# Output projection of a 64-head attention from two half-precision parts, its value bias folded into the output bias

### What is the reference?

```python
def proj(x, W, bias):
    y = (x @ W.T + bias).reshape(b, s, H, dk, M)
    return jnp.transpose(y, (0, 2, 1, 3, 4))
qh, kh, vh = proj(q, Wq, bq), proj(k, Wk, bk), proj(v, Wv, bv)
def interfere(x):
    return x + 0.1 * amp[0] * jnp.einsum('bhsdi,hij->bhsdj', x, interference)
qh, kh, vh = interfere(qh), interfere(kh), interfere(vh)
scores = jnp.einsum('bhqdm,bhkdm->bhqkm', qh, kh) / math.sqrt(dk)
weights = jax.nn.softmax(scores, axis=3)
out = jnp.einsum('bhqkm,bhkdm->bhqdm', weights, vh)
out = jnp.transpose(out, (0, 2, 1, 3, 4)).reshape(b, s, dm)
return out @ Wo.T + bo
```

### Which lines change?

The output weights are loaded into a buffer of an earlier layer, scaled, and split in a high and a low half-precision part; the attention's output is split likewise in every round, and each projection is twelve half-precision products in place of four in single precision. The value bias goes once through the output weights and is added to the output bias, so the values are copied without a bias, those of the first batch element by VectorE and those of the second by ScalarE. The loads of the f3 weights, which overwrite the buffer of the output weights, wait for the low part. The value scale is no longer put on the output in each round but in the sum with the residual.

```diff
--- before.py
+++ after.py
...
-                sp.wait_ge(sem("w_lo"), 6)
-                sp.dma_start(wo[:], a["wo3"].rearrange("(k p) n -> p k n", p=P)).then_inc(sem("ld_w3"), 16)
...
+                sp.wait_ge(sem("x0_sel"), TILES)
+                sp.dma_start(bo, a["bo3"].partition_broadcast(P)).then_inc(sem("ld_bo"), 16)
+                sp.wait_ge(sem("f1_out"), NPAIR)
+                sp.dma_start(wo32, a["wo3"].rearrange("(k p) n -> p k n", p=P)).then_inc(sem("ld_bo"), 16)
...
                 sp.wait_ge(sem("f2_biased"), TILES)
+                sp.wait_ge(sem("w3_lo"), KD + 1)
...
-                    pool.wait_ge(sem("w3_max"), 3 * KD + 2)
+                    pool.wait_ge(sem("w3_max"), 3 * KD + 3)
...
+                dve.wait_ge(sem("ld_bo"), 32)
+                nc.vector.tensor_reduce(w3s[:, 0, 2:3], wo32.rearrange("p k n -> p (k n)"), AX.X, ALU.max,
+                                        apply_absolute_value=True).then_inc(sem("w3_max"), 1)
...
                 def v_rows(t, par, bank=7):
 
                     dve.wait_ge(sem("x3_v"), t + 1)
-                    for b in range(BT):
-                        rows_b = slice(b * C, (b + 1) * C)
-                        src = ps[rows_b, bank, :].rearrange("p (s u h d) -> p s u h d", s=H3, u=2, h=2)
-                        off = bv[rows_b, :].rearrange("p (s u h d) -> p s u h d", s=H3, u=2, h=2)
-                        for hd in range(2):
-                            dst = vz[hd * C:(hd + 1) * C, par, b].rearrange("p s (e w) -> p s e w", e=3)
-                            nc.vector.tensor_tensor(dst[:, :, 0:3:2, DK3 * hd:DK3 * (hd + 1)], src[:, :, :, hd, :],
-                                                    off[:, :, :, hd, :], ALU.add).then_inc(sem("x3_vz"), 1)
+                    rows_b = slice(0, C)
+                    src = ps[rows_b, bank, :].rearrange("p (s u h d) -> p s u h d", s=H3, u=2, h=2)
+                    for hd in range(2):
+                        dst = vz[hd * C:(hd + 1) * C, par, 0].rearrange("p s (e w) -> p s e w", e=3)
+                        nc.vector.tensor_copy(dst[:, :, 0:3:2, DK3 * hd:DK3 * (hd + 1)], src[:, :, :, hd, :]).then_inc(
+                            sem("x3_vz"), 1)
 
                 def out_norm(rr, r, par):
 
                     so = sem("o_steps")
                     dve.wait_ge(sem("x3_pv"), rr + 1)
                     nc.vector.reciprocal(rden, den).then_inc(so, 1)
-                    dve.wait_ge(so, 2 * rr + 1)
-                    nc.vector.scalar_tensor_tensor(oT[:, par, r, :], num, inv_kv, rden, ALU.mult,
-                                                   ALU.mult).then_inc(so, 1)
+                    dve.wait_ge(so, O_STEPS * rr + 1)
+                    nc.vector.scalar_tensor_tensor(rden, num, O_SCALE, rden, ALU.mult, ALU.mult).then_inc(so, 1)
+                    dve.wait_ge(so, O_STEPS * rr + 2)
+                    nc.vector.tensor_copy(oT16[:, par, 0, r, :], rden).then_inc(so, 1)
+                    dve.wait_ge(so, O_STEPS * rr + 3)
+                    nc.vector.tensor_tensor(oT16[:, par, 1, r, :], rden, oT16[:, par, 0, r, :], ALU.subtract).then_inc(
+                        so, 1)
 
                 def finish(t):
                     dve.wait_ge(sem("x3_wo"), t + 1)
                     dve.wait_ge(sem("x3_biased"), t + 1)
-                    nc.vector.tensor_tensor(x[:, t, :], x[:, t, :], bk(7), ALU.add).then_inc(sem("x3_x"), 1)
+                    nc.vector.scalar_tensor_tensor(x[:, t, :], bk(7), inv_o, x[:, t, :], ALU.mult,
+                                                   ALU.add).then_inc(sem("x3_x"), 1)
...
-                    if i == 4:
-                        dve.wait_ge(sem("fold_out"), 14)
-                        nc.vector.tensor_scalar(bv, bv, s_kv, None, ALU.mult).then_inc(sem("x3_bv"), 1)
+                    if i == 3:
+                        dve.wait_ge(sem("fold_mm"), 15)
+                        nc.vector.tensor_tensor(bo, bo, bk(5), ALU.add).then_inc(sem("fold_out"), 1)
...
-                dve.wait_ge(sem("x3_bv"), 1)
                 dve.wait_ge(sem("zeros3"), 1)
                 v_rows(0, 0, 1)
                 q_cols(0, 0, 2)
                 norm(1)
+                dve.wait_ge(sem("w3_hi"), KD + 1)
+                nc.vector.scalar_tensor_tensor(wo16[:, 1], wo32, s_wo, wo16[:, 0], ALU.mult, ALU.subtract).then_inc(
+                    sem("w3_lo"), 1)
...
+                nc.scalar.activation(wo16[:, 0], wo32, ACT.Copy, scale=s_wo).then_inc(sem("w3_hi"), 1)
+
+                def v_half(t, par, bank=7):
+
+                    act.wait_ge(sem("x3_v"), t + 1)
+                    rows_b = slice(C, 2 * C)
+                    src = ps[rows_b, bank, :].rearrange("p (s u h d) -> p s u h d", s=H3, u=2, h=2)
+                    for hd in range(2):
+                        dst = vz[hd * C:(hd + 1) * C, par, 1].rearrange("p s (e w) -> p s e w", e=3)
+                        nc.scalar.activation(dst[:, :, 0:3:2, DK3 * hd:DK3 * (hd + 1)], src[:, :, :, hd, :],
+                                             ACT.Copy).then_inc(sem("x3_vz"), 1)
+                act.wait_ge(sem("zeros3"), 1)
+                v_half(0, 0, 1)
...
-                            if last:
+                            if not last:
+                                v_half(t + 1, 1 - par)
+                            else:
                                 up_half(up16_0, 0)
                         elif inside(t + 2):
...
+                        if ph == "f2" and i == 3:
+                            pe.wait_ge(sem("fold_out"), 15)
...
+                        if ph == "f2" and i == 2:
+                            fold(14)
...
+                    elif n == 14:
+                        pe.wait_ge(sem("fold_out"), 14)
+                        pe.wait_ge(sem("ld_bo"), 32)
+                        for c in range(KD):
+                            last = nc.tensor.matmul(bk(5), bvT[:, c, :], wo32[:, c, :], start=c == 0, stop=c == KD - 1)
...
-                def project(lhs, w, done, between=None):
+                def project(o16, done, between=None):
 
                     for k in range(KD):
                         if k == KD // 2 and between is not None:
                             between()
-                        last = nc.tensor.matmul(bk(7), lhs[:, k, :], w[:, k, :], start=k == 0, stop=k == KD - 1)
+                        for hw_, ho in PASSES:
+                            last = nc.tensor.matmul(bk(7), o16[:, ho, k, :], wo16[:, hw_, k, :],
+                                                    start=k == 0 and hw_ + ho == 0, stop=k == KD - 1 and hw_ == 1)
                     last.then_inc(sem(done), 1)
...
-                    after(pe, sem("o_steps"), 2 * rr)
+                    if rr > 0:
+                        pe.wait_ge(sem("o_steps"), O_STEPS * (rr - 1) + 2)
...
-                            pe.wait_ge(sem("o_steps"), 2 * ROUNDS * t)
-                            project(oT[:, nxt], wo, "x3_wo", between)
+                            pe.wait_ge(sem("o_steps"), O_STEPS * ROUNDS * t)
+                            pe.wait_ge(sem("w3_lo"), KD + 1)
+                            project(oT16[:, nxt], "x3_wo", between)
...
```

More of the change, by code:

```diff
@@ L36 @@
 W_SCALE = 16384.0
-WORK = 13200
+O_SCALE = 2.0 ** -19
+WORK = 13180
 W_HEAD = 3072
@@ L65, in xattn_ffn_program @@
         w16 = wx[:, 0:3 * KD * D].bitcast(F16).rearrange("p (w k h n) -> p w k h n", w=3, k=KD, h=2)
-        w3s = sb("w3s", [P, 12, 2], F32)
+        w3s = sb("w3s", [P, 12, 3], F32)
         bT = sb("bT", [P, 2, KD], F32)
@@ L129, in xattn_ffn_program @@
         LATE = (3 * FC - LATE_FC) * D
-        bv = wide[:, LATE:LATE + D]
+        bvT = wide[:, LATE:LATE + D].rearrange("p (c n) -> p c n", c=KD)
         bo = wide[:, LATE + D:LATE + 2 * D]
@@ L136, in xattn_ffn_program @@
         inv_kv = w3s[:, 9, 0:1]
-        s_kv = w3s[:, 9, 1:2]
+        s_wo = w3s[:, 7, 2:3]
+        inv_o = w3s[:, 9, 2:3]
         def hold(dve):
@@ L286, in xattn_ffn_program @@
             ag2 = spare[:, 2 * (D + 2):2 * (D + 2) + KD * HC["f2"]]
-            wk3 = own([P, 3, 2])
+            wk3 = own([P, 3, 3])
             row_sq = own([P, TILES])
             w3max = own([P, 3 * KD])
+            WO_STAGE = KD * (D + HC["f0"])
+            wo32 = wide[:, WO_STAGE:WO_STAGE + KD * D].rearrange("p (k n) -> p k n", k=KD)
+            wo16 = wo[:].rearrange("p k n -> p (k n)").bitcast(F16).rearrange("p (h k n) -> p h k n", h=2, k=KD)
             emap = s1([P, E0, NR1])
@@ L345, in xattn_ffn_program @@
             vz = region(W_VZ, W_OT)([P, 2, BT, H3 * VZ]).rearrange("p r b (s w) -> p r b s w", w=VZ)
-            oT = region(W_OT, W_OWN)([P, 2, KD, P])
+            oT16 = region(W_OT, W_OWN)([P, 2, 2, KD, P], F16)
+            O_STEPS = 4
             rden = hwT[:, 0, :]
@@ L493, in _ @@
                 sp.dma_start(ones[:], a["c_ones"]).then_inc(sem("ld_x3_const"), 16)
-                sp.wait_ge(sem("x0_sel"), TILES)
```

(38 more changed lines are left out.)

### What does the profiler show before the change?

The page is one execution under the profiler, slowest core; times in us unless marked ns, Lnnn a source line. Parts: engine busy times, 40 slices in busy tenths (PEclk is TensorE's granted clock), DMA queues, the critical chain, the costliest instruction groups (busy, mean ns, idle before and its releaser), DMA issues.

```text
span 1263.0 us, 27058 instructions
## 1 busy us (share of the span) xinstructions
PE 1141.2 (90%) x10442; PEld 699.6 (55%) x10442; DVE 811.5 (64%) x1441; ACT 521.0 (41%) x1126; POOL 439.3 (35%) x944
## 2 busy tenths in 40 slices
PE   8498997987997769987999999999979999999997
PEld 2143554765555545565766666666645555555554
DVE  3787773565656665776888888888863353543634
ACT  3864356885456844632322243334462111111110
POOL 0368576234442354944344355444430000000000
PEclk9699998998999989998999999999999999999999
DMA  9600000335002400081000000000000000000000
GB/s 346 178 0 1 1 1 15 114 114 189 1 1 92 145 25 1 1 338 32 10 11 19 10 11 11 19 10 2 28 2 1 1 34 1 15 19 0 34 1 35
DMA packets 31713, 58.94 MB, mean 47 GB/s; under 512 B 4432, under 2 KB 7632, under 8 KB 31504
## 3 DMA queue, kind: packets, MB, share of 16 engines
q1 hardware_dynamic: 31600, 57.35, 13.7%
HBM read 53.14 MB, written 4.19 MB: 45 GB/s over the span
## 4 chain that ended last, share of the span: by engine, by line
PE 61%; DVE 21%; ACT 9%; issue 5%; DMA 3%; POOL 0%; DVEq 0%; SPq 0%; ACTq 0%; POOLq 0%
PE ps L1613 10%; PE ps L1932 7%; PE ps L1917 7%; PE ps L1918 7%; PE ps L1771 5%; PE ps L1755 4%; PE ps L1640 3%; PE ps L1803 3%; DVE work L1105 3%; PE ps L1595 2%; PE ps L220 2%; DMA work<-in_ctxT 2%; DVE work L1164 2%; DVE work L1168 2%; PE ps L1795 2%
## 5 line engine op out<-in xcount | busy, mean ns | idle before, releaser
L1613 PE MATMUL ps<-wide,work 128*128 128x512 f16 (+3 forms) x1152 | 167.9, 305 | 2.4 <-DVE work L816 2.4
L145 POOL TENSOR_TENSOR held<-ln_const 1x1 f32<-1x1 f32 x304 | 63.6, 209 | 297.4 <-ACT scratch L160 276.5
L1226 DVE SCALAR_TENSOR_TENSOR wx<-ps,work,wx 128x512 f32<-128x512 f32 x56 | 42.0, 751 | 170.3 <-ACT wx L1558 170.3
L1470 ACT ACTIVATE work<-ps 128x1024 f32<-128x1024 f32 x64 | 65.5, 1024 | 195.7 <-PE ps L1803 195.7
L1558 ACT ACTIVATE wx<-ps,work 128x512 f32<-128x512 f32 x56 | 38.5, 688 | 250.2 <-PE ps L1918 250.2
L1613 PEld LDWEIGHTS ps<-wide,work 128*128 128x128 f16 x1152 | 92.4, 102 | 68.8 <-issue 3.4
L1917 PE MATMUL ps<-work,wx 128*128 128x512 f16 x336 | 127.9, 381 | 0.8 <-ACT wo L1547 0.8
L1918 PE MATMUL ps<-work,wx 128*128 128x512 f16 x336 | 127.3, 379 | 0.0
L1932 PE MATMUL ps<-down_r,hid_r 128*128 128x512 f32 x448 | 121.9, 414 | 4.8 <-DVE hid_r L1232 4.8
L1771 PE MATMUL ps<-work,wx 128*128 128x128 f16 x1536 | 97.5, 221 | 12.5 <-POOL work L626 6.5
L1771 PEld LDWEIGHTS ps<-work,wx 128*128 128x128 f16 x1536 | 88.4, 98 | 28.6 <-issue 21.3
(11 more groups left out here) (251 smaller groups left out, 2152.9 us busy)
## 6 DMA issues: line engine op xcount, KB each, us to landing
work<-in_ctxT SPq DMA_DIRECT2D x48, 256.0 KB, 2.6
work<-in_ctx SPq DMA_DIRECT2D x32, 256.0 KB, 2.7
x<-in_x SPq DMA_DIRECT2D x2, 2048.0 KB, 16.6
out<-x SPq DMA_DIRECT2D x16, 256.0 KB, 2.0
wide<-in_gate_t SPq DMA_DIRECT2D x1, 3584.0 KB, 12.5
wide<-in_up_t SPq DMA_DIRECT2D x1, 3584.0 KB, 20.8
wx<-in_ctx SPq DMA_DIRECT2D x3, 1024.0 KB, 10.9
wide<-in_w SPq DMA_DIRECT2D x1, 3072.0 KB, 13.2
```

Of the source, the lines that this page charges most:

```text
L1613: last = nc.tensor.matmul(dst, xs[:, part, k, :], w[ph][:, k, cols], start=k == 0 and part == 0 and w is w_hi, stop=closed and k == KD - 1 ...
```

### How long did it take before?

| | |
|---|---|
| median of three runs | 1263.17 us (1260.49 to 1266.03) |
| profiled execution, its own time | 1264.82 us |
| its span in the profile | 1263.0 us |
| PE busy | 1141.2 us (90%) |
| DVE busy | 811.5 us (64%) |
| ACT busy | 521.0 us (41%) |
| POOL busy | 439.3 us (35%) |
| mean granted TensorE clock | 0.966 |

### What happened to the run time?

New time over old: 1.0329, so slower.

| | before | after |
|---|---|---|
| median | 1262.18 us (4 runs) | 1305.8 us (1299.81 to 1307.5, 4 runs) |
| ratio to before, 95% interval | | 1.0329 (1.0304 to 1.0354) |
| profiled execution, its own time | 1264.82 us | 1299.81 us |
| its span | 1263.0 us | 1297.8 us |
| mean granted TensorE clock | 0.966 | 0.958 |

A forecast was written before the change was run, and what follows sets the result against it. The prediction took TensorE to be bound by a transfer at the start of the 64-head stage. It summed 1263.2 us + 14.2 us up to there - 4.2 us in the tiles = 1273.2 us, range 1266 to 1280 us.

The forecast's parts named there:

- The late loads: Start of the 64-head stage: the three weight loads wait for the output weights' low half and start 9.9 us later, unhidden.
- The bias product: Ahead of the weight loads: four added single-precision 128x512 products in a stretch where TensorE is busy, +3.8 us.
- the maximum over the output weights: Ahead of the weight loads: taking the maximum over the output weights adds perhaps 0.5 us.
- The steps on VectorE: Added copy and subtraction, 0.5 us a round; tiles net -0.6 us in six early, nothing later, -1 us at the end.
- The gain on TensorE: In each later tile of the 64-head stage the projection falls from 3.96 to about 2.9 us with half-precision products.

### Why was the prediction wrong?

**The main cause.** The prediction saw a slower kernel, but only by 10 us (1273.2 us, up to 1280); it took 1305.8 us, 3.3% more than before. The split of the output projection into half-precision parts costs all of it: with the projection put back in single precision, and the rest of the change kept, the kernel took 1264.1 us, a ratio of 1.0006 to before. The cost has three parts. Some 16 us are VectorE waiting for GpSimd in its two added steps of each round: with the attention output kept in PSUM, so that those steps had at most one input in SBUF, the same steps took 0.29 us each time and the ratio fell from 1.0329 to 1.0201 (the intervals leave roughly 9 to 23 us). Some 12 to 13 us are the late loads of the last layer's weights: with the output weights split before the end of the layer ahead, the ratio fell from 1.0329 to 1.0229, and of this 10.1 us are seen in the traces at the start of the stage. With both mended it was 1.0100. The last 1% is the time of the two steps themselves: without them, in a kernel that leaves out the low part of the output, it was 0.9940, so they cost 1.6%, the 1.0% that was left and the 0.6% by which that kernel is below before.

**The late loads: right.** The step said that the three weight loads would be issued 9.9 us late, after the low part of the output weights on VectorE, and that the transfer behind them would pass all of it on. They were issued at 551.33 in place of 540.41 us, of which 1.15 us came from ahead of the stage; the low part took 2.27 us where 2.4 was estimated; the transfer took 28.12 us, as before (28.14).

**The bias product: right, but the traced execution hid it.** The step said that folding the value bias puts four single-precision products, 3.8 us, into a stretch in which TensorE is busy. They took 3.63 us on TensorE's chain. Even so the third adapter layer ended only 1.15 us later in the traced execution of the changed kernel: it began 1.5 us earlier, and its first 48 products took 6.76 us in place of 7.60, as TensorE's clock rose sooner (0.81 granted from 464 to 466 us, 0.50 before). A kernel with the output in PSUM and the output weights split early has the bias product too; in its traced execution the layer began as late as before, its clock was 0.50 in the same stretch, and the layer ended at 544.17 in place of 540.41 us, 3.8 us later. So the early start is not tied to the change, as far as one trace of each kernel tells; what decides it is open. The 0.5 us that the sum gave to the maximum over the output weights do not show: VectorE took 2.28 us for it, the trace shows nothing that waited for it, and in the same kernel the layer began 0.1 us later than before.

**The steps on VectorE: the step that failed.** The prediction gave the copy and the subtraction 0.5 us together in each round, and netted the tiles to a gain: 0.6 us in each of six early ones, nothing in the later ones, and 1 us at the end, 4 to 5 us in all (these terms add up to 4.6 us, the sum took 4.2). The tiles lost 22.5 us instead: 0.6 us in each of four early ones and 1.5 to 3.4 us in each of eight later ones; only the last three gained, by 1.1 us. 0.5 us is what the two steps take alone (0.23 and 0.29 us). In the stage they took 0.68 and 0.45 us on the mean, and up to 2.80 and 1.03 us; each of the long ones ended within 0.2 us after a GpSimd instruction on SBUF. The length had been taken from a scaled product with one input in PSUM (0.35 us), which never met this wait; the two new steps have all their inputs in SBUF. With the output kept in PSUM the early tiles took 23.34 us, a gain of 0.4 us, near the 0.6 us that the prediction had netted. The trace of before had the sign of it: the normalisation, SBUF to SBUF, took 2.08 us beside a GpSimd conversion of 2.31 us, and 0.54 us when it was not held up. The prediction named it as slow and did not ask what the new steps would do in the same place.

The Trainium skill, page "SBUF — State Buffer", section "Who interferes with whom", says that VectorE's second pair of SBUF ports is GpSimd's only one, held by one of them for a whole instruction. It says that copies and casts can run in a mode that takes this pair, that an instruction with two SBUF inputs contends with a GpSimd instruction that reads SBUF, and that one with at most one SBUF input outside such a mode does not contend. The traces agree: up to 2.80 us for a cast from SBUF to SBUF that takes 0.23 us alone, 1.03 us for a subtraction of two SBUF tensors, and 0.29 us for all 64 of either once the source was in PSUM.

**What came on top.** The prediction had no term for TensorE's clock. In the later tiles the longer row of VectorE steps left TensorE without work for 2.88 us, after which the granted clock was in some tiles at half speed: 24 products took 2.72 us in place of 1.50. That makes the difference between tiles of 26.6 and of 27.9 us, some 5 us in all over four such tiles. From the first sum with the residual to the last the mean granted clock was 1.00 in the kernel before and in the one with single precision, and 0.96 to 0.98 in the traced executions of the kernels that split the output and have the two steps. How many tiles meet it differs from execution to execution: with the output weights split early the stage had 0.96 and its tiles took 4.3 us more than those of the changed kernel, whose traced execution, with 0.98, was its fastest. This share is read from the traces alone and lies inside the three parts above; no kernel isolates it.

**The gain on TensorE: real, and hidden.** The prediction put the twelve half-precision products about 1 us below the four in single precision. With the two VectorE steps left out, the early tiles took 22.31 us, against 23.31 us with single precision. VectorE's chain takes that gain back. In the kernel with single precision, which keeps the rest of the change, the early tiles took 0.45 us less than before and the later ones the same (24.57 us). That VectorE's fewer value copies give the 0.45 us, and that its chain at the tile's end hides them later, fits the traces but was not tested by itself.

### What carries over to other kernels?

Before adding small VectorE steps, look at what GpSimd does in the same stretch, and take the price of each new step from rows that read the same memories: from SBUF to SBUF a cast took up to twelve times its own length here, from PSUM never more than its own. When a buffer is reused by a transfer, every step that keeps the buffer busy is on that transfer's path, and the loads queued behind it wait too; do such preparation in an earlier stage. A saving on TensorE of 1 us a tile is only worth what VectorE's chain leaves of it.

### What did the runs show of the hardware?

A VectorE step that waits shows in the profile as a longer step and not as idle time before it. Whether it goes on after the GpSimd instruction that holds it up differs. At the end of a tile the copy's record starts at 730.55 us, GpSimd's running product ended at 730.99 us, and the copy ended only at 733.34 us, behind GpSimd's following conversion (730.95 to 733.26 us); eight copies did so. In the second of a tile's four rounds, where GpSimd makes two products of 1.02 us back to back from 621.01 us, the copy that started at 621.55 us ended at 622.13 us, while the second product was still running. What decides between the two is open.

Writing the scaled product back to PSUM cost nearly nothing over writing it to SBUF (0.30 and 0.29 us), and the copy from PSUM took 0.29 us where the one from SBUF takes 0.23 us alone.
